# A recurrence over 256 steps with attention worked in between: where the transposes and position scores stand, how query products lie in PSUM, who moves the sums, and how many columns two products stream

### What is the reference?

```
x: [4, 256, 128]; f: [4, 128, 16]; cond: [4, 128]
y = gelu(x @ W.T + low rank part of f + fc_bias + cond)          # 1. conditioning
q, k, v = y @ Wq, y @ Wkv;  16 heads of 64
dots = (q k^T + q . rel_emb[clip(i - j, -64, 64)]) / 8           # 2. attention with position scores
x1 = x + softmax(dots) v @ Wo + bo
for t in range(256):                                             # 3. recurrence, state h [4, 128]
    z = sigmoid(x1[t] @ W_z + h @ U_z + vz)
    r = sigmoid(x1[t] @ W_r + h @ U_r + vr)
    hh = tanh(x1[t] @ W + (r * h) @ U + vh)
    h = (1 - z) * h + z * hh
out = x1 + experts(h)                                            # 4. top-1 of 8 experts, per token
```

### What was edited?

- In TensorE's queue the transposes move from the even step's Be to the odd step's Ao, and the position scores from the odd step's Ao to the even step's Be. The places of the fill pieces are drawn up anew, and VectorE takes the fills in an order of its own (`plan_pieces`), "o" first, once in each odd step.
- A q or g piece is written to PSUM at every fourth column, so that a bank holds its four heads interleaved; VectorE then reads and writes in order. `oT` is laid out the same way and read by the "o" products at every fourth column.
- `move_o` goes from VectorE to ScalarE, one half turn later; `move_e` and `fill_e` change their slots.
- VectorE's reciprocal goes from the end of a turn to the start of the next, behind q. b1 comes from `scaled` (the state by 4096, a new operation) and tz, no longer from b.
- z's product streams up to 128 columns: the state and what lies behind it in `hist`, which is zero. r's older term streams up to 60: `b1` and `b2` are 60 wide, zero behind the first 4. The products add zeros to columns whose turn comes later; at a bank's end they are cut. GpSimd clears the longer buffers at the start.

```diff
 LEAD = 4
 
+OLD_COLS, Z_COLS = 60, CH * B
+
 FIRST = 20
...
@@ -60,15 +62,15 @@
 
 
 
-PERIOD = [("o", -1, 3), ("q", 1, 0), ("q", 1, 1), ("o", 0, 0), ("g", 1, 0), ("o", 0, 1), ("g", 1, 1), ("g", 1, 2),
-          ("o", 0, 2), ("g", 1, 3)]
-
-PLACES = [(k, s) for k in range(UNITS) for s in (("Be", "Ao") if k % 2 == 0 else ("Be", "Ao", "Bo"))]
+PERIOD = [("o", -1, 3), ("q", 1, 0), ("q", 1, 1), ("o", 0, 0), ("g", 1, 0), ("g", 1, 1), ("o", 0, 1), ("g", 1, 2),
+          ("g", 1, 3), ("o", 0, 2)]
+
+PLACES = [(k, s) for k in range(UNITS) for s in (("Be", "Ao", "Bo") if k in (1, 2, 3, 5, 7, 9, 12, 15) else ("Be", "Ao"))]
+ORDER = ("Be", "Ao", "Bo", "W2o")
 
 FILLS = [("q", 0, 0), ("q", 0, 1)] + [("g", 0, s) for s in range(QUADS)]
 BEGIN = len(FILLS)
-FILL_AT, EMPTY_AT = {}, {}
-_next = -UNITS
+FILL_AT, FILLED = {}, {}
 for _c in range(NCH + 1):
     for _i, (_kind, _dc, _s) in enumerate(PERIOD):
         if not 0 <= _c + _dc < NCH:
@@ -76,14 +78,30 @@
         _j = len(FILLS)
         FILLS.append((_kind, _c + _dc, _s))
         for _p in range(4):
-            _k, _slot = PLACES[(4 * _i + 4 + _p) % len(PLACES)]
-            _turn = (_c + (4 * _i + 4 + _p) // len(PLACES)) * UNITS + _k
-            FILL_AT[_turn, _slot] = (_j, _p)
-
-        for _h in range(1 if _kind == "o" else 2):
-            _next = max(_next + 1, _turn + (_slot == "Bo"))
-            EMPTY_AT[_next] = (_j, _h)
+            _k, _slot = PLACES[(4 * _i + 3 + _p) % len(PLACES)]
+            FILLED[_j] = ((_c + (4 * _i + 3 + _p) // len(PLACES)) * UNITS + _k, _slot)
+            FILL_AT[FILLED[_j]] = (_j, _p)
 FILL_NO = {f: j for j, f in enumerate(FILLS)}
+
+
+EMPTY_AT, PIECES = {}, {}
+
+
+def plan_pieces():
+    left = [(j, p) for j in range(BEGIN, len(FILLS)) for p in range(1 if FILLS[j][0] == "o" else 2)]
+    when = lambda turn, slot: turn * len(ORDER) + ORDER.index(slot)
+    n = 0
+    while left:
+        ready = [x for x in left if when(*FILLED[x[0]]) < when(n, "W2o")]
+        ready = [x for x in ready if FILLS[x[0]][0] == "o"] or ready
+        if ready:
+            left.remove(ready[0])
+            EMPTY_AT[n] = ready[0]
+            PIECES[ready[0][0]] = len(EMPTY_AT)
+        n += 1
+
+
+plan_pieces()
 
 
 def build(nc, x, side, cond, w_cond, fc_bias, wq, wkv, wo, bo, rel,
...
         gT = sb("gT", [128, 2, QUADS, B, CH, 4])
-        oT = sb("oT", [128, 2, 2, PAIRS, B, CH])
+        oT = sb("oT", [128, 2, 2, 2, B, CH, 4])
         e_sb = sb("e_sb", [128, ROWS, RW])
         pos = sb("pos", [128, SLOTS, T])
...
         b_sb = sb("b_sb", [128, 2, B])
-        b1 = sb("b1", [128, 2, B], F16)
-        b2 = sb("b2", [128, 2, B], F16)
+        scaled = sb("scaled", [128, 2, B])
+        b1 = sb("b1", [128, 2, OLD_COLS], F16)
+        b2 = sb("b2", [128, 2, OLD_COLS], F16)
         g_sb = sb("g_sb", [128, 2, B])
-        hist = sb("hist", [128, T + 1, B])
+        hist = sb("hist", [128, T + CH, B])
 
         lg = sb("lg", [128, EXPERTS])
...
 
+        def wide_cols(t, n):
+
+            at = t % TOK * B
+            return slice(at, min(at + n, 512))
+
         def chunk_cols(c):
...
-            return to.rearrange("p b t a -> p a b t")
+            return to.rearrange("p b t a -> p b (t a)")
 
         def fill_in(j):
-            return fill_bank(j)[:, :].rearrange("p (a b t) -> p a b t", a=4, b=B)
+            return fill_bank(j)[:, :].rearrange("p (b n) -> p b n", b=B)
 
...
-            pool.memset(hist[:, 0:1, :], 0.0)
+            pool.memset(hist[:, :, :], 0.0)
+            pool.memset(b1[:, :, :], 0.0)
+            pool.memset(b2[:, :, :], 0.0)
             pool.memset(zeros[:, :], 0.0).then_inc(zeros_ok, 1)
...
-                        pe.wait_ge(f_ready, emptied_count(j - 2))
+                        wait_emptied(j - 2)
                     if kind == "o":
                         pe.wait_ge(o_ready, c * UNITS + 4 * s + 4)
-                to = fill_bank(j)[:, p * 128:(p + 1) * 128]
+                to = fill_bank(j)[:, :].rearrange("p (b t a) -> p b t a", b=B, a=4)[:, :, :, p]
                 part = yT4[:, :, c * CH:(c + 1) * CH]
                 if kind == "q":
                     a = 4 * s + p
@@ -395,8 +423,8 @@
                     ins = mm(to, m_sb[:, s // 2, s % 2 * 4 + p, :], part, start=True, stop=True)
                 else:
                     a = s % 2 * 4 + p
-                    ins = mm(fill_bank(j)[:, 0:128], vo_sb[:, s // 2, a, :],
-                             oT[:, c % 2, s // 2, a, :, :].rearrange("p b t -> p (b t)"), start=(p == 0), stop=(p == 3))
+                    ins = mm(fill_bank(j)[:, 0:128], vo_sb[:, s // 2, a, :], oT[:, c % 2, s // 2, s % 2, :, :, p],
+                             start=(p == 0), stop=(p == 3))
                 if p == 3:
                     ins.then_inc(f_done, 1)
 
...
@@ -486,10 +514,10 @@
 
                 if slot == "Ae" and 0 <= n < N_UNITS:
                     scores(n)
-                if slot == "Be" and 0 <= n - 1 < N_UNITS:
+                if slot == "Be" and 0 <= n + LEAD < N_UNITS:
+                    positions(n + LEAD)
+                if slot == "Ao" and 0 <= n - 1 < N_UNITS:
                     transpose_p(n - 1)
-                if slot == "Ao" and 0 <= n + LEAD < N_UNITS:
-                    positions(n + LEAD)
                 if slot == "Bo" and 0 <= n - 1 < N_UNITS:
                     values(n - 1)
...
@@ -602,8 +630,9 @@
                     mm(r_bank[:, gate_cols(t)], urg[:, :], g_sb[:, before, :], start=False, stop=True,
                        skip_group_check=True).then_inc(r_done, 1)
                     pe.wait_ge(d_ok, t)
-                    mm(z_bank[:, gate_cols(t)], uz[:, :], hist[:, t, :], start=False, stop=True,
-                       skip_group_check=True).then_inc(z_done, 1)
+                    to = wide_cols(t, Z_COLS)
+                    mm(z_bank[:, to], uz[:, :], hist[:, t:t + (to.stop - to.start) // B, :].rearrange("p t b -> p (t b)"),
+                       start=False, stop=True, skip_group_check=True).then_inc(z_done, 1)
                 if t % CH == 0:
                     inputs(t // CH, 2)
                 turn(n, "Ao" if odd else "Ae")
...
+                    to = wide_cols(t + 1, OLD_COLS)
+                    n_old = to.stop - to.start
                     pe.wait_ge(b1_ok, t + 1)
                     for k in range(3):
-                        mm(r_bank[:, gate_cols(t + 1)], urb[:, k, :], b1[:, now, :], start=False, stop=True, skip_group_check=True)
+                        mm(r_bank[:, to], urb[:, k, :], b1[:, now, 0:n_old], start=False, stop=True, skip_group_check=True)
                     pe.wait_ge(b2_ok, t + 1)
                     for k in range(2):
-                        mm(r_bank[:, gate_cols(t + 1)], urb[:, k, :], b2[:, now, :], start=False, stop=True, skip_group_check=True)
+                        mm(r_bank[:, to], urb[:, k, :], b2[:, now, 0:n_old], start=False, stop=True, skip_group_check=True)
                     if (t + 1) % CH == 0:
                         inputs((t + 1) // CH, 1)
                 tile_work(t, "B")
...
                 cp(pt_sb[:, n % 2, :], to_bank[:, 0:T]).then_inc(pt_ready, 1)
+
+            def move_o(n):
+                c, quad, e, half, b = unit(n)
+                if n % UNITS == 0 and c >= 2:
+                    act.wait_ge(f_done, FILL_NO["o", c - 2, 3] + 1)
+                act.wait_ge(o_done, n + 1)
+                cp(oT[:, c % 2, e, half, b, :, :].rearrange("p t a -> p (t a)"), to_bank[:, T:T + 128]).then_inc(o_ready, 1)
 
             def late(i):
                 if not on_act(i):
@@ -737,9 +775,11 @@
 
             def turn(n, slot):
                 if slot == "V1e" and 0 <= n + LEAD - 1 < N_UNITS:
-                    move_e(n + LEAD - 1)
-                if slot == "V2e" and 0 <= n + LEAD - 1 < N_UNITS:
                     fill_e(n + LEAD - 1)
+                if slot == "V2e" and 0 <= n + LEAD < N_UNITS:
+                    move_e(n + LEAD)
+                if slot == "V2e" and 0 <= n - 2 < N_UNITS:
+                    move_o(n - 2)
                 if slot == "V1o" and 0 <= n - 1 < N_UNITS:
                     move_pt(n - 1)
                 if slot == "V2o" and 0 <= n < N_UNITS:
...
 
-            def move_o(n):
-                c, quad, e, half, b = unit(n)
-                if n % UNITS == 0 and c >= 2:
-                    dve.wait_ge(f_done, FILL_NO["o", c - 2, 3] + 1)
-                dve.wait_ge(o_done, n + 1)
-                cp(oT[:, c % 2, e, 4 * half:4 * half + 4, b, :].rearrange("p a t -> p t a"),
-                   to_bank[:, T:T + 128].rearrange("p (t a) -> p t a", a=4)).then_inc(o_ready, 1)
-
-            def emptied(j, h):
+            def piece(j, p):
                 kind, c, s = FILLS[j]
                 dve.wait_ge(f_done, j + 1)
                 if kind != "o":
-                    two = slice(2 * h, 2 * h + 2)
-                    cp(fill_out(j)[:, two], fill_in(j)[:, two]).then_inc(f_ready, 1)
```

(27 more changed lines are left out.)

25 lines of the change are left out of this document (14 added, 11 removed).

### What did one profiled run look like?

The page is one execution under the profiler, slowest core; times in us unless marked ns, Lnnn a source line. Parts: engine busy times, 40 slices in busy tenths (PEclk is TensorE's granted clock), DMA queues, the critical chain, the costliest instruction groups (busy, mean ns, idle before and its releaser), DMA issues.

```text
span 1001.6 us, 16491 instructions
## 1 busy us (share of the span) xinstructions
PE 970.5 (97%) x5217; PEld 884.4 (88%) x5217; DVE 469.9 (47%) x2546; ACT 319.9 (32%) x1482; POOL 6.0 (1%) x27
## 2 busy tenths in 40 slices
PE   6788999999999999999999999999999999999997
PEld 5666899999999999999999999999999999889997
DVE  1255544445454454445454444445444445434443
ACT  4544333333333333333333333323333333222222
POOL 2000000000000000000000000000000000000000
PEclk9999655555555555555555555555555555555556
DMA  5233111111111111111111111111111111000000
GB/s 167 73 91 91 45 41 40 40 40 34 45 36 45 34 46 34 46 34 40 40 40 40 34 45 35 45 34 45 34 47 34 46 46 40 1 1 4 6 7 8
DMA packets 46030, 41.35 MB, mean 41 GB/s; under 512 B 7404, under 2 KB 45560, under 8 KB 45944
## 3 DMA queue, kind: packets, MB, share of 16 engines
q1 hardware_dynamic: 45504, 39.71, 15.0%
q10 hardware_dynamic: 440, 0.59, 0.2%
HBM read 20.95 MB, written 19.33 MB: 40 GB/s over the span
## 4 chain that ended last, share of the span: by engine, by line
PE 89%; DVE 2%; issue 1%; ACT 1%; DVEq 0%
PE bank L449 12%; PE bank L434 11%; PE bank L605 11%; PE bank L602 10%; PE bank L426 8%; PE bank L442 6%; PE bank L398 6%; PE bank L614 6%; PE bank L395 6%; PE bank L536 3%; PE bank L393 2%; PE bank L623 1%; PE bank L576 1%; PE bank L526 1%; PE bank L626 1%
## 5 line engine op out<-in xcount | busy, mean ns | idle before, releaser
L614 PEld LDWEIGHTS bank<-q_sb,uc 128*128 128x128 f32 x512 | 151.2, 330 | 25.7 <-DVE q_sb L970 5.1
L605 PE MATMUL bank<-hist,uz 128*128 128x4 f32 x510 | 143.9, 352 | 0.0
L602 PE MATMUL bank<-g_sb,urg 128*128 128x4 f32 x510 | 140.6, 346 | 1.0 <-DVE g_sb L981 0.7
L449 PE MATMUL bank<-pt_sb,y_nat 128*128 128x128 f32 x512 | 141.4, 427 | 0.1
L434 PE MATMUL bank<-yT,gT 128*128 128x256 f32 x256 | 140.1, 647 | 0.0
L605 PEld LDWEIGHTS bank<-hist,uz 128*128 128x128 f32 x510 | 138.3, 331 | 0.0
L785 ACT ACTIVATE tr<-bank 128x4 f32<-128x4 f32 x256 | 44.3, 173 | 290.6 <-PE bank L602 289.5
L970 DVE SCALAR_TENSOR_TENSOR q_sb<-tr,hist 128x4 f32<-128x4 f32 x256 | 41.8, 163 | 192.1 <-ACT tr L785 192.1
L602 PEld LDWEIGHTS bank<-g_sb,urg 128*128 128x128 f32 x510 | 128.5, 312 | 1.7 <-DVE g_sb L981 1.5
L793 ACT ACTIVATE hh<-bank 128x4 f32<-128x4 f32 x256 | 44.3, 173 | 264.3 <-PE bank L614 264.3
L449 PEld LDWEIGHTS bank<-pt_sb,y_nat 128*128 128x128 f32 x512 | 115.5, 311 | 0.4 <-ACT pt_sb L640 0.2
(11 more groups left out here) (142 smaller groups left out, 1237.2 us busy)
## 6 DMA issues: line engine op xcount, KB each, us to landing
skew<-e_sb SPq DMA_DIRECT2D x128, 143.5 KB, 2.1
pos<-skew SPq DMA_DIRECT2D x128, 128.0 KB, 2.7
x_nat<-in_x SPq DMA_DIRECT2D x1, 512.0 KB, 4.6
...
```

Source lines behind the costliest of these rows:

```text
L449: ins = mm(to_bank[:, T:T + 128], y_nat[:, 2 * b + r, :], pt_sb[:, n % 2, r * 128:(r + 1) * 128], start=(r == 0), stop=(r == 1))
L602: mm(r_bank[:, gate_cols(t)], urg[:, :], g_sb[:, before, :], start=False, stop=True, skip_group_check=True).then_inc(r_done, 1)
L605: mm(z_bank[:, gate_cols(t)], uz[:, :], hist[:, t, :], start=False, stop=True, skip_group_check=True).then_inc(z_done, 1)
L614: mm(c_bank[:, gate_cols(t)], uc[:, :], q_sb[:, now, :], start=False, stop=True, skip_group_check=True).then_inc(c_done, 1)
```

### How long did it take before?

| | us |
|---|---|
| median of 3 runs | 1003.47 |
| profiled execution | 1003.37 |
| its span | 1001.6 |
| TensorE busy (matmul) | 970.5 (97%) |
| TensorE weight loads | 884.4 (88%) |
| VectorE busy | 469.9 (47%) |
| ScalarE busy | 319.9 (32%) |
| mean granted TensorE clock | 0.557 of full speed |

### Faster or slower?

Run time went down by 28.8%.

The changed kernel takes 717.71 us (median of 5 runs, 711.34 to 719.79) against 1003.47 us: the ratio is 0.712, with an interval of 0.708 to 0.716. Where the runs of a kernel fall into a faster and a slower group, ratios here take the faster one, against the runs of the kernel before on the same chip. The profiled execution took 711.34 us, its span is 709.2 us. The forecast was 679 us, in a range of 615 to 785 us.

What follows compares the result with a forecast made beforehand. TensorE was taken as the bound, at half clock for 216 of 256 steps. Before step 0 91.5, attention steps 481, last steps 90, end 15 and 1.8 around the span gave 679 us, range 615 to 785.

Steps and rivals of the forecast that it cites:

- The zeros hold the clock through the attention stretch: Attention steps of the recurrence: some 400 more columns a step keep TensorE at 2.4 GHz, 481 us in place of 765.
- The third rival: Recurrence: the clock stays at 1.2 GHz and the older term's columns cost time, 1021 us or about 1000; chance 0.10.
- A pair takes 4.45 us: Attention stretch at 2.4 GHz: an even step of 2.17 us plus an odd one of 2.29; 108 pairs, 481 us.
- The odd step: Second step of a pair: 2.29 us, with TensorE waiting from about 1.2 to 1.42 us for ScalarE's copy of pt.
- The even step: First step of a pair: 2.17 us, set by VectorE's list, against 1.9 us for TensorE's own stream.
- Strided writes: Rival: q and g pieces writing every fourth PSUM column run at half rate, +35 us, 714 us in all; chance 0.16.
- The turns before step 0 get shorter by 8 us: Attention turns before the recurrence: each of 19 loses about 0.4 us from 2.91, saving 8 us, 0 to 12.
- The last 39 steps take 90 us: Final steps without attention: mostly at the upper clock level, 2.3 us a step, 90 us (74 to 122).
- The clock comes and goes: Rival: a third of the attention steps run at 3.54 us, 97 us come back, about 780 us in all; chance 0.16.

Runs made afterwards that it cites:

- no zeros: The changed kernel with z's product and r's older term back at 4 columns, all moves of work kept: 1007.39 us, ratio 1.011.
- only zeros: The kernel before with just the two wider products and the longer buffers, no work moved: 751.56 us, ratio 0.754.
- sum copied first: The changed kernel with ScalarE's copy of the sums ahead of its move of e in the same slot: 710.82 us, ratio 0.701.
- two mended: The changed kernel with oT laid out in order and ScalarE's copy of the sums ahead of its move of e: 688.27 us, ratio 0.683.
- the change again: The changed kernel run once more, unaltered, on the same chip as two later variants: median 733.77 us, ratio 0.706 from its faster runs.

### Why was the prediction right, and where not?

*The zeros hold the clock through the attention stretch.* Right, and shown: with the zeros gone the gain is gone (no zeros), with the zeros alone most of it is there (only zeros). The third rival, the clock unchanged, was wrong. The busy share does not tell the two levels apart: 0.99 at 89% busy and 0.51 at 100%, in one kernel (only zeros). The Trainium skill (TensorE: Matmul & The Clock Gate, Part 1) says that activity releases the throttle; the traces agree only if activity is not the same as a busy engine, since no zeros was busy 338.00 of 338.00 us at 0.50.

*A pair takes 4.45 us.* Measured 4.41 us, even 2.19 (2.17 forecast), odd 2.22 (2.29). The odd step is right in its mechanism, the 0.22 us for pt included. The even step is right by its sum, which is luck, and wrong in its cause. I had VectorE's list as the later of the two, with g to start 1.93 us behind r's product; it starts after 1.58 us (300.30 to 301.88 us), because the small operations follow one another closer than I had spaced them: scaled and the reciprocal start 0.09 and 0.07 us behind the one before, where I had booked 0.16 each. TensorE sets that step, at 2.12 us where I had 1.9. I had booked 0.235 us for each of its f32 products; in the timeline above z takes 0.31 us (300.52 to 300.83; its columns, which I had taken as covered), positions 0.39 (301.56 to 301.95) and the piece 0.33 (to 302.28), whose weight load begins with the product at 301.95 us and hides behind nothing. The read at every fourth column of oT, to which the forecast gave no term, adds 0.12 us a pair on the mean. (My two steps add up to 4.46 us, not 4.45, and 0.06 us of the odd one's wait, from 1.36 to 1.42 us, has no row behind it.)

*Strided writes.* The rival with 0.16 was wrong. The g products that write every fourth column take 292 ns a record in the change (L423) and 290 ns in the same kind of stretch before (L395, 20 to 99.5 us); over the whole span only zeros, which writes them in order, has 300 ns (L402). The Trainium skill (SBUF — State Buffer, Door 1) says that non-contiguous PSUM patterns slow matmuls significantly: no sign of it here. The same passage has SBUF lines of 16 bytes, with a penalty where each access is on a new line: there the trace agrees, 417 against 301 ns. I had read the rule for the output alone.

*The turns before step 0 get shorter by 8 us.* This is the step that failed: step 0 came 18 us later. I had said that the turn loses 0.4 us once the sum's copy is gone from between reciprocal and normalization. The wait for the normalized row did go, and two others came in its place, both from the change; two turns of it in part:

```profile
92.48 0.52 PEld L477 LDWEIGHTS bank<-pt_sb,y_nat 128*128 128x128 f32 x4 [0.44 <-ACT pt_sb L671]
...
94.31 0.28 ACT L671 ACTIVATE e_sb<-bank 128x132 f32<-128x132 f32 x1 [1.20 <-PE bank L454]
94.48 0.27 ACT L671 ACTIVATE oT<-bank 128x128 f32<-128x128 f32 x1
...
94.90 0.41 PE L470 MATMUL bank<-ident,pn_sb 128*128 128x128 f32 x2 [0.21 <-ACT oT L671]
...
95.78 0.30 PEld L477 LDWEIGHTS bank<-pt_sb,y_nat 128*128 128x128 f32 x2 [0.44 <-ACT pt_sb L671]
```

The copy of the sum, now behind the move of e on ScalarE, holds the transposes; and the values, now close behind the transposes, wait for the copy of pt. I had booked that second wait in the odd step and forgotten it in the turn. At 2.4 GHz the turn takes 3.39 us and not 2.5. With the sum copied first it is 3.11, with the sums in order as well (two mended) 2.96, as before the change: so even then the moves save nothing in a turn.

The other cause is the clock. In every profiled execution here but two, the kernel before and the sum copied first, it falls between 29 and 48 us and stays down for 10 to 44 us; windows of the change:

```profile
15.00:31.00 16.00, 11.36 (x105) 10.13 (x103) 0.02 (x1) 10.93 (x23) 4.07 (x8) 1.00 0.24 60
31.00:58.00 27.00, 25.20 (x85) 18.53 (x86) 5.76 (x22) 8.22 (x28) 0.00 (x0) 0.51 0.23 63
```

Before the fall TensorE was busy 71% of the time, waiting for ScalarE (1.22 us for the first moved e alone). Only zeros, with the order of before, fell there too and came to step 0 at 106.2 us; by that kernel some 7 of the 18 us are the clock's alone and some 11 come with the turns, which is an estimate. Part of it is chance: the change fell at 31.6 us in one execution and at 47.3 us in another (the change again). And the kernel before may have been lucky in its profiled execution. Many of its later runs took 1009 to 1012 us at a mean clock of 0.546, against 1003 us at 0.557; by the two levels that is some 20 us less at 2.4 GHz, an estimate, and a fall before step 0 would fit it. Why some executions keep their clock through that place is open: no run moved it in time by itself, and no trace of a run of 1009 us was kept.

*The last 39 steps take 90 us.* 95.5 us, at the upper level for 60% of them. Filling the cut columns didn't help (107 us), so the falls there have another cause, which wasn't tried.

*The clock comes and goes*, with 0.16, was a part of the truth and not a case of its own: one fall at step 125, of 10 us in the profiled run and of 55 us in another, and the runs of one and the same kernel lie some 25 us apart.
